# An adapter term moved to another PSUM bank, with VectorE adding it, and a later start of Pool's weight work

### Which function is being tuned?

```python
def lora_add(base, inp, A, B):                     # per sample b, adapter chosen by lora_indices
    t = einsum('bri,bni->bnr', A[idx], inp)        # rank 16
    return base + einsum('bor,bnr->bno', B[idx], t) * 0.5
gate = lora_add(x @ W_gate.T, x, A_gate, B_gate)   # x: 8 x 128 x 512, F = 1376
up   = lora_add(x @ W_up.T,   x, A_up,   B_up)
act  = silu(gate) * up
down = lora_add(act @ W_down.T, act, A_down, B_down)
w    = (weight_q - zero_point) * scale             # int4 values, groups of 128
out  = x + down @ w.T + bias
```

### What was edited?

The negated copy `t_neg` goes away, and so do the two matmuls a tile that used it. The adapter term of the second half's up is written to `ps_b` after VectorE has read that bank (`g1_made`), with a start of its own, and VectorE adds `ps_b` to `c3` after it has added `ps_c` (`up2_adapted`). `p7_done` is signalled by the product, ahead of the adapter term. Pool waits for the second tile of `wd_lo`, not for `wl_lo`, before it starts on `wq`.

```diff
@@ buffers @@
-        t_neg = at("t_neg", "mask", [P, HALF], F32R)
@@ gpsimd @@
-            pool.wait_ge(wl_loed, 2)
+            pool.wait_ge(wd_loed, 2)
             pool.wait_ge(wq_landed, 16)
@@ scalar @@
-                if u == 4:
-                    act.wait_ge(ts_loed, 2)
-                    nc.scalar.activation(t_neg[0:KL, :], t_stack[0:KL, 1, HALF:NT].bitcast(F32), ACT.Copy, scale=-1.0
-                                         ).then_inc(t_negated, 1)
@@ vector, add_up @@
                 nc.vector.tensor_tensor(c3[j % 2], sum_ps[j % 2][2][:, :], c3[j % 2], ALU.add).then_inc(up2_made, 1)
+                dve.wait_ge(b22_done, j - SUMS + 1)
+                dve.wait_ge(up2_made, j - SUMS + 1)
+                nc.vector.tensor_tensor(c3[j % 2], sum_ps[j % 2][1][:, :], c3[j % 2], ALU.add).then_inc(up2_adapted, 1)
@@ vector, times_up @@
-                    dve.wait_ge(up2_made, j - SUMS + 1)
+                    dve.wait_ge(up2_adapted, j - SUMS + 1)
@@ tensor @@
-            def adapt(ps, j, h, g, negated=False):
+            def adapt(ps, j, h, g, first=False):
                 for p in range(2):
-                    t = t_neg[0:KL, p * PT:(p + 1) * PT] if negated else \
-                        t_stack[0:KL, g, h * HALF + p * PT:h * HALF + (p + 1) * PT]
-                    mm_of = mm(ps[:, p * PT:(p + 1) * PT], b_stack[0:KL, 2 * h + p, j, g * P:(g + 1) * P], t, start=False,
+                    mm_of = mm(ps[:, p * PT:(p + 1) * PT], b_stack[0:KL, 2 * h + p, j, g * P:(g + 1) * P],
+                               t_stack[0:KL, g, h * HALF + p * PT:h * HALF + (p + 1) * PT], start=first and p == 0,
                                stop=False, skip_group_check=True)
                 return mm_of
@@ tensor, sum_tile @@
-                product(ps_a, w_sum_of(3), x_sum_of(3))
-                adapt(ps_a, j, 1, 1).then_inc(p7_done, 1)
+                product(ps_a, w_sum_of(3), x_sum_of(3)).then_inc(p7_done, 1)
+                pe.wait_ge(g1_made, n)
+                adapt(ps_b, j, 1, 1, first=True).then_inc(b22_done, 1)
                 project_act(2 * j - 2)
                 project_act(2 * j - 1)
                 pe.wait_ge(c3_copied, n)
                 product(ps_a, quarter[2], x_sum_of(4))
-                if j == SUMS:
-                    pe.wait_ge(t_negated, 1)
-                adapt(ps_a, j, 1, 1, negated=True)
                 adapt(ps_a, j, 0, 1).then_inc(p4_done, 1)
```

More of the change, by code:

```diff
@@ L186, in adaln_ffn @@
         sh_hied, sh_loed = sem("sh_hied"), sem("sh_loed")
-        xs_made, xs_hied, xs_loed, t_negated = (sem(n) for n in ("xs_made", "xs_hied", "xs_loed", "t_negated"))
+        xs_made, xs_hied, xs_loed = sem("xs_made"), sem("xs_hied"), sem("xs_loed")
         q_hied, q_loed, s_made, s_hied, s_loed = (sem(n) for n in ("q_hied", "q_loed", "s_made", "s_hied", "s_loed"))
@@ L191, in adaln_ffn @@
         c1_copied, c2_copied, c3_copied = sem("c1_copied"), sem("c2_copied"), sem("c3_copied")
-        g1_made, g2_made, up2_made = sem("g1_made"), sem("g2_made"), sem("up2_made")
+        g1_made, g2_made, up2_made, up2_adapted, b22_done = (
+            sem(n) for n in ("g1_made", "g2_made", "up2_made", "up2_adapted", "b22_done"))
         a_hied, a_loed, ad_hied, ad_loed = sem("a_hied"), sem("a_loed"), sem("ad_hied"), sem("ad_loed")
```

### What did one profiled run look like?

How to read it: one execution, slowest core, us unless ns; L and a number is a source line. 1 busy time by engine, 2 the same in 40 slices (tenths; PEclk the granted TensorE clock), 3 DMA queues, 4 the chain that set the end, 5 groups by cost and what they waited for, 6 DMA issues and landing times.

```text
span 228.0 us, 2906 instructions
## 1 busy us (share of the span) xinstructions
PE 222.9 (98%) x1102; PEld 188.6 (83%) x1102; DVE 141.8 (62%) x202; ACT 101.8 (45%) x153; POOL 56.4 (25%) x54
## 2 busy tenths in 40 slices
PE   8999999999999999999999999997999999999995
PEld 7889988888878888888888888886888888888884
DVE  3977779999896969696966727778411701112222
ACT  5861976876455656564646334635211601110000
POOL 3387778000000000000000230059290004920000
PEclk9999999999999999999999999999999999999999
DMA  6978628930002020202000181761803007401222
GB/s 199 401 234 244 209 84 257 252 121 0 0 3 92 0 95 0 92 0 92 3 1 0 44 255 30 271 233 14 287 0 115 0 0 222 151 0 72 110 97 92
DMA packets 9278, 24.91 MB, mean 109 GB/s; under 512 B 1392, under 2 KB 2288, under 8 KB 9136
## 3 DMA queue, kind: packets, MB, share of 16 engines
q1 hardware_dynamic: 7216, 18.62, 24.4%
q0 software_dynamic: 1616, 5.83, 8.8%
q10 hardware_dynamic: 432, 0.27, 0.4%
HBM read 22.62 MB, written 2.10 MB: 108 GB/s over the span
## 4 chain that ended last, share of the span: by engine, by line
PE 93%; DVE 3%; ACT 2%; issue 0%
PE gate_ps L1015 16%; PE up_ps L1015 13%; PE up_ps L1087 11%; PE gate_ps L1087 9%; PE gate_ps L946 4%; PE up_ps L946 4%; PE up_ps L1120 4%; PE gate_ps L1120 3%; PE td_ps L931 3%; PE td_ps L1120 2%; PE td_ps L972 2%; PE td_ps L970 2%; PE gate_ps L1023 2%; PE td_ps L979 2%; PE up_ps L1023 2%; DVE td_a L841 2%
## 5 line engine op out<-in xcount | busy, mean ns | idle before, releaser
L352 POOL DMA_INDIRECT wl_raw<-in_b_dn,rows x4 | 3.9, 966 | 89.9 <-PE up_ps L1023 89.0
L647 DVE SCALAR_TENSOR_TENSOR b_stack<-b_hi,lo_rows,b_raw 96x1024 fp32r<-96x1024 f32 x11 | 14.0, 1276 | 2.8 <-ACT b_hi L425 2.8
L853 DVE TENSOR_TENSOR dt_lo<-gate_ps,dt_hi 128x512 fp32r<-128x512 f32 x4 | 2.7, 687 | 20.0 <-ACT dt_hi L579 20.0
L389 POOL TENSOR_TENSOR res<-res,bias_t 128x512 f32<-128x512 f32 x8 | 10.0, 1294 | 20.2 <-DMA res<-in_x 20.2
L425 ACT CAST b_hi<-b_raw 96x1024 fp32r<-96x1024 f32 x11 | 11.5, 1047 | 6.2 <-DMA b_raw<-in_b_early,rows 4.8
L539 ACT CAST act_hi<-silu 128x512 fp32r<-128x512 f32 x7 | 4.3, 620 | 19.8 <-DVE silu L800 19.8
L579 ACT CAST dt_hi<-gate_ps 128x512 fp32r<-128x512 f32 x4 | 2.3, 587 | 22.1 <-PE gate_ps L1100 22.1
L694 DVE TENSOR_TENSOR wd_lo<-wd_raw,wd_hi 128x1280 fp32r<-128x1280 f32 x4 | 6.9, 1734 | 7.1 <-ACT wd_hi L459 7.1
L1087 PE MATMUL up_ps<-act_hi,wd_hi 128*128 128x512 f32 x40 | 9.8, 391 | 0.0
L1087 PE MATMUL gate_ps<-act_hi,wd_hi 128*128 128x512 f32 x40 | 9.8, 390 | 0.0
L1087 PE MATMUL up_ps<-act_lo,wd_hi 128*128 128x512 f32 x40 | 9.7, 389 | 0.0
(11 more groups left out here) (255 smaller groups left out, 639.5 us busy)
## 6 DMA issues: line engine op xcount, KB each, us to landing
q_raw<-in_w_sum SPq DMA_DIRECT2D x7, 512.0 KB, 3.4
wd_raw<-in_w_dn SPq DMA_DIRECT2D x4, 640.0 KB, 3.9
x_raw<-in_x_t SPq DMA_DIRECT2D x8, 256.0 KB, 4.1
zs_in<-in_zs SPq DMA_DIRECT2D x4, 512.0 KB, 6.5
res<-in_x SPq DMA_DIRECT2D x8, 256.0 KB, 4.5
out_y<-res SPq DMA_DIRECT2D x7, 256.0 KB, 2.0
w_raw<-in_w_gu SPq DMA_DIRECT2D x3, 512.0 KB, 5.6
wq_int<-in_wq SPq DMA_DIRECT2D x1, 1024.0 KB, 4.9
```

Of the source, the lines that this page charges most:

```text
L352: nc.gpsimd.indirect_dma_start(out=dst, out_offset=None, in_=table, in_offset=bass.IndirectOffsetOnAxis(ap=at_row, axis=0)).then_inc(lande ...
L389: nc.gpsimd.tensor_tensor(res[:, n, :], res[:, n, :], bias_t[:, :], ALU.add).then_inc(biased, 1)
L647: nc.vector.scalar_tensor_tensor(out=b_stack[0:KL, :, j, :], in0=b_hi[0:KL].bitcast(F32), scalar=lo_rows[0:KL, 0:1], in1=b_raw[0:KL, :, j, :],
```

### What were the times without the change?

| what | before |
|---|---|
| median of 3 runs | 229.83 us (229.66 to 230.22) |
| the profiled execution | 229.73 us, span 228.0 us |
| TensorE (PE) busy | 222.9 us, 98% of the span, 1102 matmuls |
| VectorE (DVE) busy | 141.8 us (62%) |
| ScalarE (ACT) busy | 101.8 us (45%) |
| Pool busy | 56.4 us (25%) |
| granted TensorE clock | full (1.00) in all stretches |
| TensorE busy from 60 to 141 us (the summed tiles) | 81.0 of 81.0 us |
| TensorE busy from 141 to 160 us (start of down) | 17.7 of 19.0 us |
| waits of TensorE put down to another engine | 1.3 us for `act_lo` of L847 (DVE), 1.1 us at the start |
| Pool's work on `wq_val` | from 149.18 us to 170.96 us |

### What happened to the run time?

The edit saved 1.3% of the run time.

| what | before | after |
|---|---|---|
| median, same chip | 229.75 us (6 runs) | 226.94 us (6 runs) |
| ratio after to before | | 0.987, 95% interval 0.984 to 0.990 |
| span of the profiled execution | 228.0 us | 225.1 us |
| TensorE busy, matmuls | 222.9 us, 1102 | 220.4 us, 1088 |
| VectorE busy | 141.8 us (62%) | 142.2 us (63%) |

The kernel is 2.8 us faster. One of the six runs before took 233.02 us, the other five 229.16 to 230.22 us. The next table shows where the time went. It is made of three starts on TensorE in each trace: the first product of the first summed tile, the first matmul of the down product, and the first matmul of its second tile.

The account below looks back on a forecast made before the run. TensorE was taken to bound the kernel. Removed matmuls 1.68 us, less 0.2 us of new wait, plus 1.4 us of vanished wait made 2.9 us, so 229.83 us became 226.9 us, range 226.4 to 227.9.

Parts of the forecast that it names:

- removed matmuls: Seven summed tiles: two negated adapter matmuls removed from each, a pair priced at 0.24 us, giving 1.68 us.
- a new wait: First summed tile: the moved adapter pair waits on TensorE for VectorE's first addition, some 0.3 us, charged 0.2 us.
- an old wait that goes: Start of the down stage, second half: with Pool held back, TensorE's wait of about 1.4 us goes.
- VectorE's extra addition: Seven summed tiles: an addition of about 0.69 us each falls into VectorE's slack while it resynchronises on ScalarE and TensorE.
- The strongest case against the forecast: Seven summed tiles: VectorE's extra 0.69 us lands on TensorE's path, 4.8 us, giving 231.8 us; chance of slower 0.02.
- Pool's weight work: With Pool's later start, its weight work ends a few us later, still far ahead of its use.

### Why was the prediction right?

The forecast was 226.9 us, from 229.83 us, as the sum of three terms: 1.68 us for removed matmuls, less 0.2 us for a new wait, and 1.4 us for an old wait that goes. The kernel took 226.94 us against 229.75 us, ratio 0.987 (0.984 to 0.990). The measured outcome has two causes of about the same size: 14 matmuls fewer on TensorE, which is busy all the time in the summed tiles, 1.6 us, and the end of a wait that Pool had caused by holding up VectorE, 1.5 us. Each was run alone. With the adapter part alone, Pool's wait put back, the seven summed tiles took 81.06 us instead of 82.63 us and the kernel 228.22 us; with Pool's later start alone, on the kernel before, the first tile of the down product took 15.99 us instead of 17.52 us and the kernel 227.97 us, both against 229.96 us before.

That the total agrees within 0.1 us is partly luck. The two stages gave 1.60 + 1.53 = 3.13 us, and the terms had said 2.9 us; in the profiled execution the stage ahead of the first summed tile was 0.23 us longer, and this made up the difference. The mechanisms of the three terms are borne out one by one below.

**The removed matmuls.** The forecast priced a pair at 0.24 us, the distance to the next pair's start, and not at the 0.40 us of the pair's row or twice the 0.28 us of one matmul. The later tiles bear that out: the third tile took 11.77 us before and 11.54 us after, the seventh 11.77 and 11.49 us. The six tiles behind the first became 0.23 to 0.29 us shorter each, 1.54 us together, where the price gives 1.44 us.

**The new wait in the first tile.** The moved adapter pair waits for VectorE's first addition. The forecast charged 0.2 us, since in the first summed tile that addition ended some 0.3 us behind the place of the pair. In a later tile it ended at 122.29 us, 0.94 us ahead of the pair, and no wait is seen. Measured: the first tile fell from 11.99 us (57.86 to 69.85) to 11.93 us (58.09 to 70.02), so of the 0.24 us of its removed pair 0.06 us was gained and 0.18 us lost again. That is less than the pair's delay of 0.32 us, in part because before the change TensorE stood still a little further on, where it waits for ScalarE's third copy (a matmul that would have started at 66.11 us in the stream started at 66.25 us), and that stop went away with the delay. So 1.68 - 0.2 = 1.48 us stands against 1.60 us measured: nearly all of the difference is in the later tiles.

**VectorE's extra addition.** The forecast put 0.69 us a tile into slack. It is: with the addition done twice in each tile, seven more of 0.69 us, the tiles took 81.08 us against 81.03 us and the kernel 227.16 us. The strongest case against the forecast, 4.8 us of additions on TensorE's path, did not come; VectorE waits in each tile for ScalarE and for TensorE's last gate term, and works off the delay there. How much room there was can be read in the third tile: from one `q_lo` subtraction to the next VectorE's waits sum to 2.15 us before the change, 1.22 us after it, and 0.52 us with the addition done twice. By an estimate from these sums a third addition of 0.69 us would no longer fit.

**Pool's start.** The forecast said that Pool's operations had made the adapter masks of the second half, at the start of the down stage, slow (2.83 us against 0.76 us for the same pair one half earlier) and the subtraction behind them too (1.70 us), and that TensorE waited for this. With Pool held back they took 0.76 and 0.69 us and the wait was gone, in the changed kernel and with Pool's line changed alone; with Pool's line put back and the adapter part kept they took 2.83 and 1.70 us again. The term was sized 1.4 us; the stage fell by 1.53 us. The wait of 1.31 us in the row leaves out that the matmuls on both sides of it overlap when there is no wait: the matmul ahead started at 155.29 us, its successor would have at 155.52 us and did at 156.99 us, 1.47 us later; the one behind it followed after 0.19 us instead of 0.12 us.

How the masks became slow can be read from the trace of the kernel before, here Pool's timeline:

```profile
151.24 1.51 POOL L381 TENSOR_TENSOR wq_val<-wq_val,zs_in 128x512 f32<-128x512 f32 x1 [1.45 <-DMA zs_in<-in_zs]
...
152.82 1.35 POOL L384 TENSOR_TENSOR wq_val<-wq_val,zs_in 128x512 f32<-128x512 f32 x1
...
155.01 1.28 POOL L381 TENSOR_TENSOR wq_val<-wq_val,zs_in 128x512 f32<-128x512 f32 x1
```

The first mask's row starts at 151.63 us, while Pool's subtraction ran until 152.75 us; the second fell into Pool's multiplication, which ran until 154.17 us, and the pair ended at 154.46 us, 0.29 us later. The subtraction that makes `act_lo` (the split) has its row from 155.15 us; Pool's operation ended at 156.29 us, and the split at 156.85 us, 0.56 us later. Alone such a mask takes 0.41 us and the split 0.69 us. So the times fit operations of VectorE that waited for the one of Pool that was under way, to within 0.13 us. By the Trainium skill, page "SBUF — State Buffer", section "Who interferes with whom", a VectorE instruction with two SBUF inputs contends with a GpSimd (Pool) instruction that reads SBUF. By the Trainium skill, same page, section "SBUF: two separate sides", the one of them that starts first gets the shared ports for the whole instruction, and the other fully blocks. The trace agrees, with 2.83 us for a pair of 0.76 us and with these ends.

**The rest.** The forecast had Pool's weight work end a few us later, and there it missed: it ended at 169.05 us instead of 170.96 us, 1.91 us earlier. Before, Pool waited 4.50 us for the third set of zero points, until 164.31 us, and then took 1.99 us over a subtraction of 1.29 us, beside a `wd_lo` operation of VectorE (163.65 to 165.14 us); after, it started that subtraction at 163.10 us without a wait and took 1.29 us. That moved nothing, as ScalarE first used the weights at 178.06 us before and at 175.19 us after; from the second down tile to the end both kernels took 69.99 us.

The start stage took 0.23 us more after, 58.09 for 57.86 us. Among the six profiles (both kernels and four variants) this stage ran from 57.25 to 58.86 us, in the order in which ScalarE got the first gathered adapter rows (20.08 to 21.67 us); the four with the adapter part are the four longest, so the profiles alone do not clear the change. The spans of the single runs speak for chance. An estimate of a run's start stage is its span less the other stages of that kernel's profile: for seven runs of the kernel before on one chip it gives 57.8 to 58.9 us, and for the twelve runs beside them of three variants with the adapter part 57.2 to 58.9 us. The spread of this stage also shows in the medians: the two parts run alone gained 2.0 and 1.7 us, which is more than the 2.8 us of both together, while their stages add up (1.57 + 1.53 us against 3.13 us).

### What carries over to other kernels?

Price a removed matmul by the distance between starts in its stream, and look for the tile, here the first, in which its new place meets an engine that is behind. When a small operation takes several times what the same one took a moment earlier, look at what the engine that shares its ports was doing, and move that work to a stretch where nobody waits: one changed wait was worth as much here as fourteen matmuls. An addition on an engine that waits for others in each tile is cheap as long as these waits are longer than it; doing it twice shows whether it is, and the sum of the waits that are left shows how often that can be repeated.

### What did the runs show of the hardware?

- The hold-up between Pool and VectorE went both ways, by order of start. In the kernel before VectorE came second and its mask pair took 2.83 us for 0.76 us; with Pool started after the last split of the down adapter, ahead of the second `wd_lo` operation, VectorE came first in that operation, kept its 1.49 us, and Pool's subtraction took 2.50 us for 1.30 us.
- VectorE's operations with one input in PSUM were not held up. The first two rows are of the changed kernel: the split of a down tile kept its 0.69 us beside a subtraction of Pool that had started first. The other two are of the kernel before, with 0.68 us beside a Pool cast:

```profile
155.24 1.30 POOL L380 TENSOR_TENSOR wq_val<-wq_val,zs_in 128x512 f32<-128x512 f32 x1
...
155.93 0.69 DVE L851 TENSOR_TENSOR dt_lo<-gate_ps,dt_hi 128x512 fp32r<-128x512 f32 x1 [0.27 <-ACT dt_hi L574]
```
```profile
157.93 1.88 POOL L378 CAST wq_val<-wq_int 128x512 f32<-128x512 int32 x1
...
159.26 0.68 DVE L853 TENSOR_TENSOR dt_lo<-up_ps,dt_hi 128x512 fp32r<-128x512 f32 x1
```

  By the Trainium skill, page "SBUF — State Buffer", section "Who interferes with whom", VectorE with at most one SBUF input, outside its two-port modes, does not contend with GpSimd; these rows agree. The cast itself took 1.88 us for 0.61 us, behind the `wd_lo` operation, which has both inputs in SBUF and ended at 159.34 us.
